# Last instance of the second network: sums between the other group's statistics, and an end in two halves

## The diff under test

In the last instance, the statistics of group 0's first two tiles follow the sums of group 1's first two tiles, one by one, and those of its last two tiles follow the sums of the whole group; group 0's power and mean come later in VectorE's order. ScalarE counts each square, and VectorE centres a tile behind each count, with the variance ahead of the fourth. The end of group 1 goes through scale, residual, statistics, power and mean by two tiles, twice. ScalarE normalises tiles 0 to 2, VectorE tile 3, and each half has a store of its own.

```diff
@@ sync
+            store(STEPS - 1, 0)
+            for i, tiles in enumerate(HALVES):
+                sp.wait_ge(o_half[i], len(tiles))
+                sp.dma_start(og[GROUPS - 1][:, tiles.start:tiles.stop], O[1][:, tiles.start:tiles.stop, :]).then_inc(stored[1], 16)
             for g in range(PAIR):
-                store(STEPS - 1, g)
-            for g in range(PAIR):
-                sp.wait_ge(stored[g], (STEPS + 1) * 16)
+                sp.wait_ge(stored[g], (STEPS + 1 + g) * 16)
@@ scalar
+            def last_deviations(it, l, g):
+
+                act.wait_ge(nm_ready, it * INST + (l * PAIR + g + 1))
+                for t in range(GT):
+                    act.activation(HS[:, t, :], O[g][:, t, :], ACT.Square, bias=NM[:, t:t + 1], scale=1.0,
+                                   accum_out=VS[:, t:t + 1]).then_inc(sq_done, 1)
+
+            def normalise_half(i, tiles):
+
+                act.wait_ge(nb_half, i + 1)
+                for t in tiles:
+                    act.activation(O[1][:, t, :], O[1][:, t, :], ACT.Identity, bias=NB[1][:, t:t + 1],
+                                   scale=RS[1][:, t:t + 1]).then_inc(o_half[i], 1)
...
             body(STEPS - 1, last=True)
+            normalise_half(0, HALVES[0])
+            normalise_half(1, HALVES[1][0:1])
@@ gpsimd
-            final_deviation(STEPS - 1, 1)
+            for i, tiles in enumerate(HALVES):
+                own = slice(tiles.start, tiles.stop)
+                pool.wait_ge(ve_half, i + 1)
+                pool.tensor_tensor(RS[1][:, own], VE[:, own], mhalf[:, own], ALU.pow).then_inc(rs_half, 1)
@@ vector: sums
                     dve.scalar_tensor_tensor(O[g][:, t, :], HS[:, t, :], DG[:, t:t + 1], ps[:, 0:D],
                                              ALU.mult, ALU.add, accum_out=SM[:, t:t + 1]).then_inc(drained, 1)
+                    between(t)
@@ vector: body
-                        final_statistics(it, before, 1 - g, ended)
+                        if on:
+                            final_statistics(it, before, 1 - g, ended)
                     if on:
                         maxima(*ahead)
-                    if ended:
-                        minus_mean(before, 1 - g)
-                    sums(it, l, g)
+                        if ended:
+                            minus_mean(before, 1 - g)
+                        sums(it, l, g)
+                    else:
+                        sums(it, l, g, between=lambda t: tile_statistics(it, before, pg, ended, t) if t < 2 else None)
+                        final_statistics(it, before, pg, ended, range(2, GT))
@@ vector: the end
             body(STEPS - 1, last=True)
-            count[0] = 0
-            variance(STEPS, STEPS - 1, LAYERS - 1, 1)
-            centre(LAYERS - 1, 1, range(GT))
-            ended = scale(STEPS, STEPS - 1, LAYERS - 1, 1, range(GT))
-            residual(STEPS, STEPS - 1, 1, range(GT), ended)
-            final_statistics(STEPS, STEPS - 1, 1, ended)
-            minus_mean(STEPS - 1, 1)
-            dve.wait_ge(nb_ready, STEPS * PAIR + 1)
-            dve.wait_ge(o_out, STEPS * PAIR)
+            last = LAYERS - 1, 1
             for t in range(GT):
-                ins = dve.tensor_scalar(O[1][:, t, :], O[1][:, t, :], RS[1][:, t:t + 1], NB[1][:, t:t + 1], ALU.mult, ALU.add)
-            ins.then_inc(o_out, 1)
+                if t == GT - 1:
+                    dve.wait_ge(sq_done, GT)
+                    add_variance(STEPS - 1)
+                    count[0] = 0
+                else:
+                    dve.wait_ge(sq_done, t + 1)
+                centre(*last, range(t, t + 1))
+            minus_mean(STEPS - 1, 0)
+
+            def half_chain(i, tiles, s):
+
+                s.update(scale(STEPS, STEPS - 1, *last, tiles))
+                residual(STEPS, STEPS - 1, 1, tiles, s)
+                for t in tiles:
+                    tile_statistics(STEPS, STEPS - 1, 1, s, t)
+                own(STEPS, s[tiles[-1]])
+                for t in tiles:
+                    s[t] = step(dve.bn_aggr(MV2[:, t, :], ST2[:, t, :]))
+                own(STEPS, s[tiles[-1]])
+                dve.tensor_scalar(VE[:, tiles.start:tiles.stop], MV2[:, tiles.start:tiles.stop, 1], 1e-5, None, ALU.add).then_inc(ve_half, 1)
+
+            def half_mean(i, tiles):
+
+                own = slice(tiles.start, tiles.stop)
+                dve.wait_ge(rs_half, i + 1)
+                dve.scalar_tensor_tensor(NB[1][:, own], MV2[:, own, 0], -1.0, RS[1][:, own], ALU.mult, ALU.mult).then_inc(nb_half, 1)
+
+            s = {}
+            half_chain(0, HALVES[0], s)
+            half_mean(0, HALVES[0])
+            half_chain(1, HALVES[1], s)
+            half_mean(1, HALVES[1])
+            dve.wait_ge(nb_half, 2)
+            for t in HALVES[1][1:]:
+                dve.tensor_scalar(O[1][:, t, :], O[1][:, t, :], RS[1][:, t:t + 1], NB[1][:, t:t + 1],
+                                  ALU.mult, ALU.add).then_inc(o_half[1], 1)
```

More of the change, by code:

```diff
@@ L911, in network1 @@
         nm_ready, dev_done = sem("nm_ready"), sem("dev_done")
+        sq_done, ve_half, rs_half, nb_half, o_half = (
+            sem("sq_done"), sem("ve_half"), sem("rs_half"), sem("nb_half"), [sem(f"o_half{i}") for i in range(2)])
+        HALVES = [range(0, GT // 2), range(GT // 2, GT)]
         mx_done, bias_ready, den_done = (sem(n) for n in ("mx_done", "bias_ready", "den_done"))
@@ L1175, in body @@
                         exps(*ahead)
-                    deviations(it, l, g)
+                    if on:
+                        deviations(it, l, g)
+                    else:
+                        last_deviations(it, l, g)
                     if k == 0:
@@ L1357, in diagonal, with sums @@
                 dve.tensor_reduce(DG[:, :], ES[:, :, :], AX.X, ALU.add).then_inc(dg_done, 1)
-            def sums(it, l, g):
+            def sums(it, l, g, between=lambda t: None):
                 n = it * INST + (l * PAIR + g)
@@ L1380, in variance, with add_variance @@
                 dve.wait_ge(dev_done, it * INST + (l * PAIR + g + 1))
+                add_variance(now)
+            def add_variance(now):
                 own(now, count[0])
@@ L1418, in residual, with tile_statistics, final_statistics @@
                         s[t] = step(ins)
[L1420 to L1426, removed]
+            def tile_statistics(now, it, g, s, t):
+                if t == GT - 1:
+                    dve.wait_ge(x_free[g], it + 1 + g)
+                else:
+                    own(now, s[t])
+                s[t] = step(dve.bn_stats(ST2[:, t, :], O[g][:, t, :]))
+            def final_statistics(now, it, g, s, tiles=range(GT)):
+                for t in tiles:
+                    tile_statistics(now, it, g, s, t)
                 own(now, s[GT - 1])
```

## The computation

```python
def layer(h, params):
    a = softmax(h @ h.T / sqrt(D));  delta = a * adj
    attn = delta / (delta.sum(-1) + 1e-10)
    ctx = (attn * upper) @ hl + diag(attn)[..., None] * hs + (attn * lower) @ hr
    o = (ctx - ctx.mean(-1)) / sqrt(ctx.var(-1) + 1e-12) * g + beta
    return relu(o)
x = layernorm(x + network0(x, adj))
x = layernorm(x + network1(x, adj))      # (x - m) / sqrt(v + 1e-5)
```

## Where the time went without the edit

| what | us |
|---|---|
| the profiled execution, its own time | 1717.15 |
| its span in the trace | 1715.3 |
| TensorE busy in the span | 1665.4 |
| start of the last combine on TensorE (24 matmuls, 4.39 us) | 1688.27 |
| last residual tile of group 0 on VectorE (L1414) | 1688.94 |
| four squares of group 1 on ScalarE begin (L1133, 0.60 each) | 1696.83 |
| normalise of group 0 on ScalarE (L1152, 2.49 us) | 1699.23 |
| power for group 1's scale on GpSimd (L1240, 1.31 us) | 1699.60 |
| scale of group 1 begins (L1399, 2.21 us) | 1701.67 |
| residual of group 1 begins (L1414, 1.96 us) | 1703.79 |
| statistics of group 1 begin (L1426, 1.93 us) | 1705.67 |
| last store is issued | 1711.3 |

### Its profile

The page is one execution under the profiler, slowest core; times in us unless marked ns, Lnnn a source line. Parts: engine busy times, 40 slices in busy tenths (PEclk is TensorE's granted clock), DMA queues, the critical chain, the costliest instruction groups (busy, mean ns, idle before and its releaser), DMA issues.

```text
span 1715.3 us, 31072 instructions
## 1 busy us (share of the span) xinstructions
PE 1665.4 (97%) x9566; PEld 1576.8 (92%) x9566; DVE 1355.3 (79%) x3110; ACT 730.2 (43%) x1654; POOL 952.5 (56%) x965
## 2 busy tenths in 40 slices
PE   8999999999999999999699999999999999999994
PEld 7888989989989898998699999999999999999994
DVE  4877777777877787787678888988888888888877
ACT  4343343334334343443344454444444454454442
POOL 4364454546446454545465756657566665666743
PEclk8999999999999999999899999999999999999997
DMA  7322223222322322333421130301313012130201
GB/s 210 89 80 87 82 81 84 84 79 79 98 76 73 83 80 79 98 96 93 100 66 20 56 63 19 84 13 55 61 36 79 1 62 54 37 79 5 69 1 37
DMA packets 210295, 117.11 MB, mean 68 GB/s; under 512 B 156480, under 2 KB 204096, under 8 KB 210240
## 3 DMA queue, kind: packets, MB, share of 16 engines
q1 hardware_dynamic: 193344, 110.13, 23.3%
q10 hardware_dynamic: 16896, 6.29, 1.7%
HBM read 78.64 MB, written 37.75 MB: 68 GB/s over the span
## 4 chain that ended last, share of the span: by engine, by line
PE 34%; DVE 6%; issue 5%; POOL 3%; ACT 1%; SPq 1%; DMA 0%; DVEq 0%; POOLq 0%; ACTq 0%
PE core_bank L1037 23%; PE core_bank L1049 6%; PE core_u L1009 2%; POOL n_hl L1222 1%; DVE core_o L1387 1%; PE core_bank L995 1%; DVE n_hb L1343 1%; DVE core_o L1369 1%; ACT n_hs L1133 1%; POOL n_ht L1216 1%; DVE core_o L1399 1%; PE core_u L1029 1%; PE core_u L1018 1%; DVE n_hs L1343 1%; PE core_u L1021 0%
## 5 line engine op out<-in xcount | busy, mean ns | idle before, releaser
L1037 PE MATMUL core_bank<-core_w,n_ht 128*128 128x384 f32 x3456 | 619.6, 336 | 2.5 <-DVE n_hb L1343 2.5
L1037 PEld LDWEIGHTS core_bank<-core_w,n_ht 128*128 128x128 f32 x3456 | 600.3, 188 | 2.8 <-DVE n_hb L1343 2.8
L350 PE MATMUL core_bank<-n_ht,core_w 128*128 128x512 f32 x1728 | 414.5, 395 | 9.1 <-DVE n_n L684 4.1
L350 PEld LDWEIGHTS core_bank<-n_ht,core_w 128*128 128x128 f32 x1728 | 323.7, 189 | 84.7 <-DVE n_ht L679 10.0
L1222 POOL TENSOR_TENSOR n_hl<-n_hb,n_hl 128x384 fp32r<-128x384 f32 x256 | 271.9, 1083 | 74.6 <-ACT n_hl L1140 74.6
L578 POOL TENSOR_TENSOR n_hl<-n_hb,n_hl 128x384 fp32r<-128x384 f32 x128 | 119.2, 942 | 263.6 <-ACT n_hl L457 263.3
L1140 ACT ACTIVATE n_hl<-n_hb 128x384 fp32r<-128x384 f32 x256 | 128.3, 521 | 202.8 <-DVE n_hb L1343 201.0
L373 PE MATMUL core_bank<-core_w,n_ht 128*128 128x384 f32 x1152 | 211.0, 335 | 0.0
L373 PEld LDWEIGHTS core_bank<-core_w,n_ht 128*128 128x128 f32 x1152 | 200.4, 188 | 2.5
L441 ACT ACTIVATE n_n<-core_bank 128x512 fp32r<-128x512 f32 x192 | 112.8, 593 | 192.2 <-PE core_bank L350 192.2
L684 DVE TENSOR_TENSOR n_n<-core_bank,n_n 128x512 fp32r<-128x512 f32 x192 | 124.1, 684 | 75.3 <-ACT n_n L441 75.2
(11 more groups left out here) (123 smaller groups left out, 2282.1 us busy)
## 6 DMA issues: line engine op xcount, KB each, us to landing
n_f<-in_x_t SPq DMA_DIRECT2D x48, 256.0 KB, 2.9
core_x<-in_x SPq DMA_DIRECT2D x16, 768.0 KB, 4.5
mid<-core_o SPq DMA_DIRECT2D x64, 192.0 KB, 1.9
x<-core_o SPq DMA_DIRECT2D x16, 768.0 KB, 3.7
core_x<-x SPq DMA_DIRECT2D x16, 768.0 KB, 4.5
out<-core_o SPq DMA_DIRECT2D x16, 768.0 KB, 3.6
n_xb<-x SPq DMA_DIRECT2D x60, 192.0 KB, 4.0
n_staging<-mid SPq DMA_DIRECT2D x32, 192.0 KB, 3.9
```

The costliest lines, as they stand in the source:

```text
L350: last = pe.matmul(ps[:, :], lhsT=W[l][side][a][:, k, c * P:(c + 1) * P], rhs=HT[g][b][:, k, :], start=(k == 0 and j == 0), stop=(k == KC ...
L1037: last = pe.matmul(ps[:, 0:D], lhsT=HT[g][:, a, c, t * P:(t + 1) * P], rhs=W[l][m][b][:, c, :], start=(c == 0 and j == 0), stop=(c == KC - ...
```

## Expected

TensorE bounds the kernel until its last combine, then a dependent VectorE, ScalarE and GpSimd chain. Issuing the last store 2.0 to 2.2 us sooner plus 1.1 from its halving sum to 3.2 us (0.19%): 1713.3 us, range 1711.7 to 1715.2.

## Measured

New time over old: 0.9981, so close to no change.

The kernel takes 1713.04 us with the change (median of 17 runs, 1710.58 to 1715.66) and 1716.46 us without (median of 17, 1714.32 to 1719.5). The ratio is 0.9981 with a 95% interval of 0.9974 to 0.9988: 3.4 us less, between 2.1 and 4.5.

What follows compares the result with a forecast made beforehand.

Steps and rivals of the forecast that it cites:

- The mean: Group 0's mean, after the reordered sums in the tail: predicted near 1693.8, 2.8 us sooner.
- just in time for the fourth sum: Last combine, predicted to end near 1692.7, early enough for the fourth sum of group 1.
- The scale: Start of the scale in the tail, at 1701.67 before: predicted 2.7 us sooner, after the variance's power ends near 1699.0.
- the price of the second power: VectorE's wait for the first half's power, with hand-overs and one more small operation: predicted cost 1.4 to 1.6 us.
- The last normalise: Final normalise, from four tiles on VectorE (1.65 us) to one on each of two engines (some 0.65): 1.0 us back.
- the compute of the halves: Halved end before its stores: second power predicted to cost 1.4 to 1.6 us, shorter normalise to return 1.0.
- The last store: Store ending the kernel, halved to 384 KB: predicted issue 2.0 to 2.2 us sooner, landing in 2.5 us, giving 1.1.
- The forecast's way to a slower end: Extra semaphore waits and small operations on the chain eat both gains and 1.5 us more, about 1718; slower: 0.04.
- the chances: Predicted odds for the whole kernel: faster by over 0.2% 0.42, within 0.2% 0.54, slower 0.04.

## Looking back

### Why the predicted time was met, and which term was mis-sized

The forecast was 1713.3 us; measured were 1713.04. The main cause of the gain is that VectorE makes the sums of the last group without first finishing the other group's statistics and waiting for GpSimd's power on them (the inverse square root of the layer norm): the sums began 1.75 us behind the first matmul of the last combine in place of 5.59. With that order alone the tail, from that matmul to the end of the span, fell from 27.0 to 24.2 us, and the kernel took 0.998 of its time before (0.9969 to 0.9991). The second cause is the shorter last store: with the change but one store of 768 KB the tail was 24.27 us, with two stores of 384 KB it was 23.15.

- The mean was to come 2.8 us sooner, as two of four statistics, an aggregation, a variance and the wait for the power leave the way ahead of the sums. It came 2.93 sooner. The forecast named the last combine, ending near 4.4 us behind its first matmul, as just in time for the fourth sum; that sum began at 4.65 and did not wait.
- The scale was to begin 2.7 us sooner. It began 2.78 sooner. The work moved behind the mean costs next to nothing, because before the change VectorE had 2.31 us there in which it waited for ScalarE's squares. With the variance put ahead of all four centred tiles, VectorE still waited 0.70 us for the squares, and the tail was 23.02 us, by 0.1 shorter: centring by tiles, another part of the change, is not what saves time.
- The step that failed is the price of the second power, 1.4 to 1.6 us in the forecast; it measured 0.96. The forecast took the power's 1.01 us from a row of four columns. On two columns it takes 0.69 us, and 0.70 in the second half, and VectorE's wait for it is 0.81 us in place of 1.12. As the last power is the shorter one too, it gives 0.3 us back; the first by itself thus costs about 1.3. The chain of waits of the kernel after shows the pair (start us, us, what):

```profile
1700.55 0.69 POOL n_rs L1303
1701.24 3.65 issue
1704.89 0.74 POOLq L866
```

  The chain follows GpSimd from one power to the next. Its 3.65 us of "issue" are not GpSimd's own: the timeline says that it waited 3.69 us there, for the variance at the end of VectorE's second half. That is the second half's work of two tiles, which runs after the first power and not beside it.

- The last normalise was to give 1.0 us back, and gave 0.94 (1.65 to 0.71). With only the end halved and the old order kept, it ended 23.00 us behind the matmul, against 22.98 before: the second power and the shorter normalise cancel. The forecast put the compute of the halves at a loss of about half a microsecond; it is zero.
- The last store was to land in 2.5 us, by an estimate between two sizes, and to give 1.1. The two landed in 2.4 and 2.5, against a median of 3.5 for the stores that end the kernel before, and the stretch from the end of the last normalise to the end of the span fell from 4.05 to 2.93 us, by 1.1. The Trainium skill, page "DMA: Bandwidth & Descriptors", section "Anatomy of one DMA — SWDGE (gpsimd) path", states for DMAs that GpSimd issues about 2.0 us of fixed cost and a part that grows with the bytes, at 436 bytes a nanosecond; by it, an estimate, the step from 768 to 384 KB is worth 0.9 us. The landing times of this case, on SyncE's queue, differ by 1.0 us, which is near it, while the fixed part of such a straight line is smaller here: by an estimate from these two sizes, 2.5 less the 1.0 for 384 KB is 1.5 us.

- The forecast's way to a slower end was that each added wait and small operation costs more than read. It did not come: the whole of the second power, with its hand-overs and less what the shorter last power gave back, cost 0.96 us.

In sum the last store was to be issued 2.0 to 2.2 us sooner (the forecast's own terms, 2.7 less 1.4 to 1.6 and 1.0 back, give 2.1 to 2.3), and the normalise ended 2.76 sooner; the tail gained 3.9 us where 3.2 were forecast. The mis-sized second power, 1.5 us in the middle of its range against 0.96, is about 0.5 of these 0.7 us. The medians differ by 3.4 us, with 2.1 to 4.5 as interval, so the time itself can't tell 3.2 from 3.9; the tail in the traces can. That the median came within 0.3 us of the forecast is thus in part luck. That the gain is clear of zero and yet not clear of 0.2%, as the chances had it, is what was measured: 0.19%, interval 0.12 to 0.26%.

### What to carry to other kernels

Behind the last matmul, look for an engine that waits for a short round trip to another (here 1.1 us for a power of four columns) with ready work of another group next in its order: put that work ahead, and put what it displaces into the next wait, here the 2.31 us under ScalarE's squares. Before the end is cut in halves, weigh one more round trip against the shorter last step; here they cancelled, and only the smaller last store was left. VectorE stood idle for 0.81 us while it waited for the first half's power, although the scale of the second half was ready: its factor had been made by 1696.87 (1695.54 + 1.33), 4.4 us before that wait ended. Put into the wait, it might save up to 0.8 us, an estimate from that idle time; this was not tried. A gain of this size is read from a row close to the change, not from whole spans.

### What the runs showed of the hardware that was not expected

Differences between profiled spans as large as the change arose ahead of where it acts. In the first 20 us the granted clock of TensorE was 0.79 of full speed before and 0.91 after, means over time at its lower level (1.2 GHz) and at its upper one (2.4 GHz), with the same code there. The first 20 us of the two kernels, before and then after (stretch, us, busy time and instructions of each engine, granted clock, DMA share, GB/s):

```profile
core 0: us, PE busy (x) PEld busy (x) DVE busy (x) ACT busy (x) POOL busy (x), PEclk, DMA share, GB/s
0.00:20.00 20.00, 13.77 (x44) 10.48 (x45) 7.78 (x17) 10.53 (x18) 11.73 (x24) 0.79 0.92 270
...
```

```profile
0.00:20.00 20.00, 12.97 (x48) 10.03 (x49) 7.82 (x17) 10.93 (x19) 11.72 (x24) 0.91 0.93 282
...
```

Among all six traces the second network's first transposes start between 840.3 and 844.7 us, a spread of 4.4 us. The clock is not all of it: with only the end halved and with the whole change they start at 840.3, and with only the order changed at 841.6, all three at a granted clock of 0.91 in the first 20 us. What else moves that start was not tried.

GpSimd's power of four columns took 1.01 us where VectorE waited for it (both powers of the final statistics before the change), and 1.31 to 1.33 where VectorE centred beside it (before at 1699.60, with the change at 1693.89 and 1695.54). With the variance put ahead of all centring it took 1.01 us at 1695.12, where VectorE mostly waited and centred only in the last 0.3 us, and 1.20 at 1696.10, beside the centring. The Trainium skill, page "SBUF — State Buffer", section "Who interferes with whom", says that a VectorE instruction with two inputs in SBUF contends with a GpSimd instruction that reads SBUF. The centring is such an instruction and the direction agrees, by 0.2 to 0.3 us; that this is the cause was not isolated by a run.
